# Destination scores fetched as windows of 16 nodes per 64 keys, with four row buffers, in a conv and graph-attention mixture-of-experts block

## The edit

A table `adst_d` of the destination scores alone is written, and for each half one gather takes, for each run of 64 keys, the 16 nodes in a row that begin with the run's first one. VectorE makes a one-hot of each key's distance from that first node (64 by 16) and picks the score by four products and four reductions. The scattered table stays as the general path: VectorE measures whether a run of 64 keys spans 16 nodes or more, and the loop of scatters has 2 rounds if none does, else 128. The row buffers go from two to four, keys are decoded two steps ahead instead of one, the order of the second list's work within the steps moves, and of the 11 expert chunks after the first sort 7 stay; 4 more go between the exchanges of the second. Some tiles are moved or share memory (not shown).

```diff
-SORTED_BY = {(-3, 0): 0, (-3, 1): 4, (-2, 0): 8, (-2, 1): 10, (-1, 0): 14}
-BLOCKS_AT, RANK2_AT, RANK3_AT, OWN_AT, TRIPS_AT = (0, 0), (0, 1), (1, 0), (1, 1), (2, 0)
+SORTED_BY = {(0, 1): 4, (1, 0): 9, (1, 1): 14}
+BLOCKS_AT, RANK2_AT, RANK3_AT, OWN_AT, TRIPS_AT = (2, 0), (2, 1), (3, 0), (3, 1), (-2, 0)
...
-EXPERT_CHUNKS = {-1: 13, 13: 11, 15: 1, 17: 1, 19: 1, 21: 1, 23: 1, 25: 1, 27: 2}
+EXPERT_CHUNKS = {-1: 13, 13: 7, 15: 2, 17: 2, 19: 2, 21: 2, 23: 2, 25: 1, 27: 1}
...
+        def halves_of_steps(engine, last_load, half):
+            for pair in range(FIRST_PAIRS):
+                for b in (0, 1):
+                    for u in (0, 1):
+                        half(2 * pair + b, u, 2 * pair + b, pair, b)
+            end = last_load() + 1
+            with engine.Fori(FIRST_PAIRS, end) as pair:
...
+                put(adst_d[0:M], node_d[:, ROW:NODE], node_back)
...
-            sp.wait_ge(starts_scattered, 16 * TILES)
+            sp.wait_ge(wide_counted, 1)
+            scatters = sp.value_load(scat_i[0:1, 0:1], min_val=2, max_val=TILES)
+            sp.wait_ge(starts_scattered, 16 * scatters)
...
+            def begin_half(k, u, b):
                 pool.wait_ge(sources_ready, 2 * k + u + 1)
...
-                if u == 0:
-                    gather(adst0[:, :], node_d, first_i[:, :], adst0_in)
+                gather(adw[:, 2 * b + u], adst_d, first_i[:, 2 * b + u:2 * b + u + 1], adw_in[2 * b + u])
+            def rows_of(w, first=0, end=T):
                 for j in range(first, end):
-                    gather(rows_g[:, u, j], node_d, srcs[:, u, j:j + 1], rows_in[u])
+                    gather(rows_g[:, w, j], node_d, srcs[:, w, j:j + 1], rows_in[w])
+            def scatter_starts(t):
+                pool.wait_ge(scat_placed, t + 1)
...
+                scatter(starts_d, scat_at[:, :], scat_of[:, :], starts_scattered, EDGES - 1)
...
-            for t in range(TILES):
-                scatter(starts_d, posi[:, 1, t:t + 1], node[:, t, ROW:NODE], starts_scattered, EDGES - 1)
...
+                if (j, u) == (0, 1):
+                    scatter_starts(0)
+                if (j, u) == (1, 0):
+                    pool.wait_ge(wide_counted, 1)
+                    scatters = pool.value_load(scat_i[0:1, 0:1], min_val=2, max_val=TILES)
+                    with pool.Fori(1, scatters) as t:
+                        scatter_starts(t)
...
+            def new_sources(k, u, pair, b):
...
+                dve.tensor_tensor(rel[:, w], clsi[:, 1:], clsi[:, 1:2].to_broadcast([P, T]), ALU.subtract)
...
+            def widest_runs():
+                sk = sorted_keys[0].bitcast(I32)
+                for a in (0, 1):
+                    dve.tensor_scalar(run_ends[:, a], sk[:, a * (T - 1):COLS:T], SRC_BITS, None, ALU.logical_shift_right)
...
+                dve.tensor_tensor(run_spans[:, 1], run_spans[:, 1], run_spans[:, 0], ALU.subtract)
...
+                dve.tensor_scalar(width[:, 3:4], width[:, 3:4], float(NEAR), None, ALU.is_ge)
+            def place_starts(t):
+                at_t = ds(t, 1)
+                dve.tensor_copy(scat_at[:, :], posi[:, 1, at_t])
+                dve.tensor_copy(scat_of[:, :], node[:, at_t, ROW:NODE].rearrange("p a h -> p (a h)")).then_inc(scat_placed, 1)
...
             find_blocks(0)
-            new_sources(0, 0)
+            new_sources(0, 0, 0, 0)
+            widest_runs()
             find_rank(0, 2)
+            new_sources(0, 1, 0, 0)
             find_rank(0, 3)
...
-            new_sources(0, 1)
+            for u in (0, 1):
+                new_sources(1, u, 0, 1)
...
+            def nearby(k, u, pair, w):
+                dve.tensor_tensor(hot, over(rel[:, w], NEAR, 2), over(nearest[:, :], T), ALU.is_equal)
+                dve.wait_ge(adw_in[w], 16 * (pair + 1))
+                dve.tensor_scalar(afar[:, :], rel[:, w], float(NEAR), None, ALU.is_ge)
...
+                for h in range(HEADS):
+                    dve.tensor_tensor(picked, hot, over(adw[:, w, h:WORDS:HEADS], T), ALU.mult)
...
+                    dve.tensor_reduce(drop[:, h], picked, AX.X, ALU.add)
...
+            def edge_scans(k, u, j, pair, b):
+                w = 2 * b + u
...
+                nearby(k, u, pair, w)
+                dve.tensor_copy(carry[:, 2], adw[:, w, 0:HEADS])
+                dve.tensor_scalar(reset[:, :, :], same[:, w], -1.0, BIG, ALU.add, ALU.mult)
...
+                dve.tensor_tensor(df[:, :, :], df[:, :, :], over(afar[:, :], HEADS), ALU.mult)
...
+                dve.tensor_tensor(df[:, :, :], df[:, :, :], drop[:, :, :], ALU.add)
...
-                if not last:
-                    new_sources(k + 1, u)
+                if not isinstance(j, int) or j >= 0:
+                    new_sources(k + 2, u, pair + 1, b)
...
+            scatters = dve.value_load(scat_i[0:1, 0:1], min_val=2, max_val=TILES)
+            with dve.Fori(1, scatters) as t:
+                dve.wait_ge(starts_scattered, 16 * t)
+                place_starts(t)
```

More of the change, by code:

```diff
@@ L159, in metaformer_block @@
         cnti = sb("cnti", [P, 4], I32)
-        srcs = sb("srcs", [P, 2, T], I32)
-        no_offset = sb("no_offset", [P, T], I32)
+        srcs = sb("srcs", [P, 4, T], I32)
         clsi = sb("clsi", [P, T + 1], I32)
-        same = sb("same", [P, 2, HEADS, T])
-        reset = sb("reset", [P, 2, HEADS, T])
+        same = sb("same", [P, 4, HEADS, T])
+        reset = sb("reset", [P, HEADS, T])
+        rel = sb("rel", [P, 4, T])
+        afar = sb("afar", [P, T])
+        nearest = sb("nearest", [P, NEAR])
+        nearest_i = sb("nearest_i", [P, NEAR], I32)
+        first_i = sb("first_i", [P, 4], I32)
+        adw = sb("adw", [P, 4, WORDS])
+        scat_i = sb("scat_i", [1, 1], I32)
+        scat_at = sb("scat_at", [P, 1], I32)
+        scat_of = sb("scat_of", [P, HEADS])
         prev_i = sb("prev_i", [P, 2], I32)
         lead = sb("lead", [P, T])
-        cont = sb("cont", [P, 2])
-        cut_off = sb("cut_off", [P, 2])
-        run_next = sb("run_next", [P, 3])
+        cont = sb("cont", [P, 4])
+        cut_off = sb("cut_off", [P, 4])
+        run_next = sb("run_next", [P, 2, 3])
         run_now = sb("run_now", [P, 3])
         first_f = sb("first_f", [P, 1])
-        first_i = sb("first_i", [P, 1], I32)
         fix_f = sb("fix_f", [P, 4])
@@ L394, in at_step @@
             return steps[ds(k, 1)].squeeze(0)
-        def halves_of_steps(engine, tail_load, half, before_loop=None):
-            for k in range(FIRST_STEPS):
-                for u in (0, 1):
[L401 to L411, removed]
+        def halves_of_steps(engine, last_load, half):
[5 more added lines that the diff above has]
+            with engine.Fori(FIRST_PAIRS, end) as pair:
+                for b in (0, 1):
+                    for u in (0, 1):
+                        half(2 * pair + b, u, "loop", pair, b)
+            for b in (0, 1):
+                for u in (0, 1):
+                    half(2 * end + b, u, b - 2, end, b)
+            return 2 * end
         def params():
@@ L570, in _ @@
             put(own_d[M:M + P], zeros[:, 0:NODE], own_stored)
+            with nc.allow_non_contiguous_dma(reason="one number per head and node"):
+                put(adst_d[0:M], node_d[:, ROW:NODE], node_back)
+            put(adst_d[M:M + NEAR], zeros[0:NEAR, 0:HEADS], node_back)
             def store_keys(l):
@@ L599, in _ @@
             sp.wait_ge(prev_zero, 1)
-            load_keys(0)
+            for k in (0, 1):
+                load_keys(k, k)
             sp.wait_ge(rank2_ready, 2)
             with nc.allow_non_contiguous_dma(reason="one number per partition"):
-                put(widths_d.unsqueeze(1), width[:, 2:3], widths_stored)
+                put(widths_d, width[:, 2:4], widths_stored)
                 sp.wait_ge(widths_stored, 16)
-                put(widths[:, :], widths_d.unsqueeze(0), widths_in)
+                put(widths[:, :, :], widths_d.unsqueeze(0), widths_in)
                 sp.wait_ge(block_ready, 1)
@@ L613, in _, with half @@
             sp.wait_ge(counted, 1)
-            sp.wait_ge(starts_scattered, 16 * TILES)
-            def half(k, u, j):
+            sp.wait_ge(wide_counted, 1)
+            scatters = sp.value_load(scat_i[0:1, 0:1], min_val=2, max_val=TILES)
+            sp.wait_ge(starts_scattered, 16 * scatters)
+            sp.nop(nofuse=True)
+            def half(k, u, j, pair, b):
                 if u == 0:
@@ L668, in _ @@
             put_back = []
-            tail = halves_of_steps(sp, lambda: sp.value_load(cnti[0:1, 1:2], min_val=FIRST_STEPS, max_val=MAX_TAIL - 1), half,
-                                   lambda: store_keys(1))
-            carries(tail + LAST_STEPS - 1)
+            tail = halves_of_steps(sp, lambda: sp.value_load(cnti[0:1, 1:2], min_val=FIRST_PAIRS, max_val=MAX_PAIRS - 2), half)
+            carries(tail + 1)
             for u in (0, 1):
-                sp.wait_ge(state_out[u], 16 * (tail + LAST_STEPS))
+                sp.wait_ge(state_out[u], 16 * (tail + 2))
```

(111 more changed lines are left out.)

124 lines of the change are left out of this document (64 added, 60 removed).

## The computation

```python
Bc, Nc, Dc = x.shape
M = Bc * Nc
h = (x_flat @ W_gat).reshape(M, HEADS, NUM_EXPERTS)
src = jnp.concatenate([edge_index[0], loops])
dst = jnp.concatenate([edge_index[1], loops])
a_src = (h * att_src).sum(-1)
a_dst = (h * att_dst).sum(-1)
e = jax.nn.leaky_relu(a_src[src] + a_dst[dst], negative_slope=0.2)
e_max = jax.ops.segment_max(e, dst, num_segments=M)
ee = jnp.exp(e - e_max[dst])
denom = jax.ops.segment_sum(ee, dst, num_segments=M)
alpha = ee / (denom[dst] + 1e-16)
msg = h[src] * alpha[:, :, None]
agg = jax.ops.segment_sum(msg, dst, num_segments=M).reshape(M, HEADS * NUM_EXPERTS) + b_gat
...
for ei in range(NUM_EXPERTS):
    g = jnp.where(topk_i == ei, w, 0.0).sum(-1)
    hh = jax.nn.gelu(x @ W1[ei] + b1[ei], approximate=False)
    out = out + g[..., None] * (hh @ W2[ei] + b2[ei])
```

## The kernel as it stood

| | before |
|---|---|
| median of 3 runs | 3057.81 us (3051.6 to 3069.35) |
| profiled execution: its own time, its span | 3061.72 us, 3059.8 us |
| busy PE, DVE, ACT, POOL | 33%, 63%, 25%, 45% of the span |
| chain that ended last | POOL 28%, DVE 20%, PE 20%, issue 12%, DVEq 11% |
| row gathers (L747) in that chain | 26% |
| starts scattered (L751) | 128 scatters, 132.9 us busy |

### Its profile

How to read it: one execution, slowest core, us unless ns; L and a number is a source line. 1 busy time by engine, 2 the same in 40 slices (tenths; PEclk the granted TensorE clock), 3 DMA queues, 4 the chain that set the end, 5 groups by cost and what they waited for, 6 DMA issues and landing times.

```text
span 3059.8 us, 21930 instructions
## 1 busy us (share of the span) xinstructions
PE 1017.4 (33%) x4867; PEld 686.3 (22%) x4867; DVE 1924.2 (63%) x3770; ACT 778.2 (25%) x1570; POOL 1368.2 (45%) x1352
## 2 busy tenths in 40 slices
PE   6777775799311004996442610000000000000000
PEld 4544454466211002664331410000000000000000
DVE  5899998999999839957886922113502211201788
ACT  3555553344111001444332310000000000000343
POOL 0000000000000067777747677777776777764750
PEclk9767775899655556997766755555555555555555
DMA  1222327922000111222211121121311311102566
GB/s 54 69 69 73 79 69 284 307 72 82 18 0 0 9 24 33 77 88 53 53 32 36 41 54 23 19 20 31 28 23 17 44 18 20 20 7 85 173 208 225
DMA packets 246704, 201.88 MB, mean 66 GB/s; under 512 B 88921, under 2 KB 194903, under 8 KB 246104
## 3 DMA queue, kind: packets, MB, share of 16 engines
q1 hardware_dynamic: 173192, 113.95, 13.6%
q0 software_dynamic: 50112, 44.45, 7.9%
q10 hardware_dynamic: 23314, 42.60, 4.0%
HBM read 93.82 MB, written 107.07 MB: 66 GB/s over the span
## 4 chain that ended last, share of the span: by engine, by line
POOL 28%; DVE 20%; PE 20%; issue 12%; DVEq 11%; ACT 4%; DMA 3%; SPq 0%; ACTq 0%; POOLq 0%
POOL sb_rows_g L747 26%; PE bank L976 6%; DVE sb_xi L1601 6%; PE bank L966 6%; DVEq L1617 4%; PE bank L892 2%; DVE sb_xi L1608 2%; DVE sb_hid_y L1461 2%; DVE sb_inv L1332 2%; PE bank L955 1%; DVEq L1363 1%; DVEq L1353 1%; PE bank L973 1%; DVE sb_y_new L2069 1%; PE bank L883 1%
## 5 line engine op out<-in xcount | busy, mean ns | idle before, releaser
L747 POOL DMA_INDIRECT sb_rows_g<-scr_node,sb_srcs x1024 | 1043.1, 1019 | 312.1 <-issue 312.1
L1608 DVE TENSOR_TENSOR sb_xi<-sb_xi 128x512 f32<-128x512 f32 (+2 forms) x852 | 426.9, 566 | 23.7 <-ACT sb_xi L1125 9.5
L1833 DVE TENSOR_TENSOR sb_score<-sb_rows_g,sb_df 128x256 f32<-128x256 f32 x16 | 10.9, 684 | 560.2 <-DMA sb_rows_g<-scr_node,sb_srcs 559.7
L747 POOL DMA_INDIRECT sb_hid_y<-scr_level,sb_row_at x8 | 8.3, 1037 | 577.7 <-DVE sb_row_at L1391 575.5
L976 PE MATMUL bank<-sb_w,sb_hid_y 128*128 128x128 f32 x2048 | 262.6, 281 | 0.0
L1601 DVE TENSOR_TENSOR sb_xi<-sb_xi 128x1024 f32<-128x1024 f32 (+2 forms) x258 | 243.3, 943 | 25.4 <-ACT sb_xi L1130 8.7
L966 PE MATMUL bank<-sb_tnT_in,sb_w 128*128 128x512 f32 x512 | 240.0, 621 | 56.8 <-DVE sb_sinks L1706 33.0
L976 PEld LDWEIGHTS bank<-sb_w,sb_hid_y 128*128 128x128 f32 x2048 | 238.2, 191 | 29.0 <-issue 29.0
L1602 DVE TENSOR_TENSOR sb_xi<-sb_xi 128x1024 f32<-128x1024 f32 (+2 forms) x258 | 244.2, 946 | 0.0
L955 PE MATMUL bank<-sb_ident,sb_xi 128*128 128x128 f32 x448 | 99.8, 410 | 398.7 <-DVE sb_xi L1602 216.5
L1148 ACT ACTIVATE sb_hid_y<-bank,sb_b1c 128x512 f32<-128x512 f32 x256 | 163.7, 691 | 238.1 <-PE bank L966 236.4
(11 more groups left out here) (318 smaller groups left out, 1907.1 us busy)
## 6 DMA issues: line engine op xcount, KB each, us to landing
scr_expert_out<-sb_y_new ACTq DMA_DIRECT2D x64, 512.0 KB, 3.8
sb_y_in<-scr_expert_out SPq DMA_DIRECT2D x32, 1024.0 KB, 6.7
scr_state<-sb_zeros POOLq DMA_DIRECT2D x6, 4096.0 KB, 54.0
sb_rows_g<-scr_node,sb_srcs POOLq DMA_INDIRECT x1024
scr_state<-sb_state SPq DMA_DIRECT2D x16, 768.0 KB, 3.3
scr_tnT<-sb_tnT SPq DMA_DIRECT2D x34, 256.0 KB, 2.0
sb_tnT_in<-scr_tnT ACTq DMA_DIRECT2D x34, 256.0 KB
sb_xa<-in_x SPq DMA_DIRECT2D x64, 128.0 KB, 2.5
```

What stands on the lines that cost most here:

```text
L747: pool.indirect_dma_start(to, None, table, bass.IndirectOffsetOnAxis(ap=index, axis=0), **kw).then_inc(s, 16)
L1608: last = dve.tensor_tensor(vb[:, :, d, :, c], va[:, :, d, :, 0], va[:, :, d, :, 1], ALU.min if c == d else ALU.max)
```

## Expected

GpSimd's stream of indirect transfers was taken to set the end from about 1080 us: 3058 - 172 (scatters) + 11 (8 more gathers) = 2897 us, with a little of the buffers' 70 us 2890 us, range 2815 to 2960 us.

## Timing with the edit

The edit cost 5.6% of the run time.

The changed kernel takes 3222.97 us (median of 9 runs, 3214.59 to 3242.38) against 3058.66 us of the kernel before (10 runs): the ratio is put at 1.0555, with a 95% interval of 1.0526 to 1.0584 (the two medians alone give 1.0537). The profiled execution of the changed kernel took 3210.89 us, with a span of 3209.1 us, 149 us more than the one before. So a time on the clock of one profile can be off by 10 to 20 us that arose ahead of the change. Counted from that start, the changed kernel's end comes 159 us later.

A forecast was written before the change was run, and what follows sets the result against it.

The forecast's parts named there:

- GpSimd's stream of transfers sets the end from 1080 us on, so 126 scatters at 1.36 us are 172 us less.: GpSimd's indirect transfers from about 1080 us to the last row gathers: 126 of 128 scatters leave, -172 us.
- GpSimd loses about 70 us in the sort; with four buffers it will wait there again, and nothing need be counted.: GpSimd during the second list's sort: about 70 us lost, four buffers could regain them, but it waits at the eighth half.
- the picking costs 11 to 12 us of VectorE a half, and behind the sort there is room for it.: VectorE per half: about nine passes, some 1.2 us each, 11 to 12 us; after the sort busy only 91 of 300 us.
- the expert chunks that move between the exchanges delay the sort.: Second list's sort on VectorE: four expert chunks moved between its exchanges delay it; no size given.
- The general path: Ahead of the first scans: 126 scatters one by one, some 4 us each, about 3300 us; called unlikely, slower overall 0.03.

## Looking back

### Why the prediction was wrong: the scatters stood in time to spare, and the sort moved ahead of a gate

**The main cause.** GpSimd issues its transfers in program order, and between the row gathers of one half and the next stands the fix-up of the step before: a gather of the state at the ends of runs, and half a step later a scatter of the mended state, which both wait for VectorE. VectorE computes the first fix-up only behind sort levels of the second list. The change put 9 of them in place of 8 ahead of the fix-up's gather, and all 14 in place of 10 ahead of its scatter. GpSimd, freed of 126 scatters and with four buffers to fill, finished three halves at 1334 us and then waited 262 us for the one and 81 us for the other. The scatter of the first fix-up left at 1769 us in place of 1653, with the gathers of 12 of the 16 halves behind it in both kernels; these 116 us, and 32 us by which those 12 halves took longer, are the 148 us between the profiles.

On VectorE the way from the first scores to that scatter grew by 147 us, from 293 to 440: the sort levels by 143, of which some 90 us are the four levels moved ahead and some 53 us longer waits for ScalarE within the levels, and the picking by 47, against 43 us less of all the rest (waits for ScalarE and for a load, which fell away). Of the 147 us GpSimd felt some 125 (116 on the profiles' clocks, whose starts differ by 10), since in the kernel before it came to the scatter 23 us after VectorE had released it.

Three runs bear this out: taking 126 of the 128 scatters out of the kernel before, with nothing else changed, left its time where it was (ratio 0.9977, 0.9956 to 0.9997); the changed kernel with its sort levels spread over the steps and the search behind them moved back, all work kept, took 3067 us in place of 3223; and with the fix-up moved one half later on GpSimd as well, 3034 us (ratio to the kernel before 0.9898, 0.9854 to 0.9941). The changed kernel with exactly the sort order of the kernel before was not run; the split above is read from the traces.

**Step: "GpSimd's stream of transfers sets the end from 1080 us on, so 126 scatters at 1.36 us are 172 us less."** This is the step that failed. It holds from about 1650 us on, behind the first fix-up, but for some 34 us of waits for VectorE. Ahead of it the stream had slack: the scatters ran from 1172 to 1347 us, while VectorE sorted, and the row gathers that followed came up against the fix-up at 1522 us all the same and waited 43 us there. Without the scatters they waited 137 us for decoded keys and 80 us for the fix-up, which was released at the same time counted from the first gather. Work taken from ahead of a wait that another engine releases is turned into wait.

**Step: "GpSimd loses about 70 us in the sort; with four buffers it will wait there again, and nothing need be counted."** The place was right and the size was wrong: the two waits came to 343 us. The prediction looked for GpSimd's wait at the eighth half's keys, which come behind the whole sort. No wait for keys shows in the changed kernel's trace from there on. The forecast missed the fix-up, whose gather stands in GpSimd's program four halves sooner and its scatter three, and whose position against the sort levels the change set anew. It also had the order the wrong way round: it counted four halves ahead of the end of the sort in place of three, where VectorE's program has the scores of three halves ahead of the last sort levels in the changed kernel and of four in the kernel before. The sort was drawn together, and the first fix-up, which stands behind it, came later for it. Decoding two steps ahead could not help: a fourth half that is decoded and has a free buffer is still not gathered while the instruction ahead of it waits.

**Step: "the picking costs 11 to 12 us of VectorE a half, and behind the sort there is room for it."** The size was off: a product took 1.97 us, not 1.2, and the reductions 1.22 us as estimated, so a half's picking took some 15 us. (The product's second operand is a row of 16 words, taken four apart and repeated for 64 keys; whether that is the reason no run shows.) And "room on VectorE" was not the measure. With the picking left out the kernel took 3135 us, 88 less than the changed one, and its stretch behind the fix-up was 50 us shorter in the profile, because GpSimd's gathers are held up beside VectorE's products (below): the 768 row gathers there took 1.006 us each against 1.070.

**Step: "the expert chunks that move between the exchanges delay the sort."** They do: VectorE waits 55 us for ScalarE in six exchanges, 8 us before. But the first scans come earlier for it: VectorE weighs the first messages at 1352 us, and at 1399 us with the chunks dealt out as before, where the changed kernel took 3212 us, 11 less. It is a small part.

**The general path**, the strongest case for slower that was named, did not come up: two scatters ran. (Its sum does not come out either: 126 scatters at 4 us are 504 us, which on 2897 us gives 3400 and not 3300.) The kernel was slower for a reason that had no place in the forecast. What stays open is what the scatters are worth once no other wait stands behind them: the best order that was run reached 3034 us, and GpSimd still waited 54 us there for the search's row numbers and 72 us for fix-ups up to 2000 us.

### What to carry to other kernels

Before work is taken out of an engine's stream, follow that engine's program past it to the next wait on another engine, and see what releases that one: if it stays, the work becomes wait, and a run with that work alone removed tells it at once. Deeper buffers let an engine run ahead only as far as its own next in-order wait, so the small transfers between the large ones have to move back along with them. When a change also moves other work (here a sort) about in a loop, list for each wait which of that work now stands ahead of it.

### What the runs showed of the hardware

A gather that GpSimd starts while VectorE multiplies two tensors lasts until about 0.8 us after that instruction's end. In the 12 halves of the changed kernel behind the first fix-up, 51 row gathers began within a product of the picking: they took 1.75 to 1.86 us and ended 0.81 to 0.83 us behind it, all of them, where a gather beside no VectorE instruction took 0.94 us. Beside the one-hot's compare of two tensors (1.22 us) and the scans (2.82 us) gathers ended 0.74 to 0.83 us behind as well. GpSimd and VectorE in a half of the changed kernel (start, duration, both us):

```profile
2261.41 0.94 POOL L769 DMA_INDIRECT sb_rows_g<-scr_node,sb_srcs  x1 [0.31 <-issue]
2261.64 1.97 DVE L1883 TENSOR_TENSOR sb_new<-sb_keep,sb_adw 128x1024 f32<-128x1024 f32 x1
2262.66 1.78 POOL L769 DMA_INDIRECT sb_rows_g<-scr_node,sb_srcs  x1 [0.30 <-issue]
2263.68 1.22 DVE L1885 TENSOR_REDUCE sb_drop<-sb_new 128x64 f32<-128x1024 f32 x1
2264.75 0.94 POOL L769 DMA_INDIRECT sb_rows_g<-scr_node,sb_srcs  x1 [0.31 <-issue]
2264.98 1.97 DVE L1883 TENSOR_TENSOR sb_new<-sb_keep,sb_adw 128x1024 f32<-128x1024 f32 x1
2266.00 1.77 POOL L769 DMA_INDIRECT sb_rows_g<-scr_node,sb_srcs  x1 [0.30 <-issue]
```

The gather that started 0.23 us ahead of a product took 0.94 us as ever; the one that started 1.02 us into it took 1.78 us and ended at 2264.44, 0.83 us behind the product's end at 2263.61. Four products a half cost GpSimd some 3.3 us that way.

The Trainium skill says in "SBUF — State Buffer", in "SBUF: two separate sides", that a transfer issued from GpSimd can be held up because VectorE locks GpSimd out of the port pair they share, so that its descriptors can't be written. The trace agrees in that GpSimd's gathers are held until VectorE's instruction ends. The section's case for this is a copy in a two-port mode; it also names a VectorE instruction with two inputs in SBUF, but only against a GpSimd instruction that reads SBUF. The instruction here is a product of two tensors in SBUF, and no run here shows which port it is.
